# Graph convolution with whole float32 products in place of split ones

## The diff under test

The operands of the four products of the convolution are no longer split. `x`, the adjacency, both weights and the three results in between stay whole in float32, and each `mm3` of the convolution becomes one float32 `pe.matmul`. Only the output of `gcn3`, which the LSTM steps read, is still split. With that go the splits of x and of three small weights, and VectorE's low parts of `gcn0` to `gcn2`. TensorE waits for the copy of ScalarE alone, where it waited for both parts. `gcn1`'s output is put into `h_f`, and ScalarE waits for the norm of the lane's unit before (`x1_kept`) ahead of it. VectorE's low parts of the LSTM weights are made behind other events. TensorE's order of events is the same.

```diff
+        mid_f = [[g[:, j * LC:(j + 1) * LC] for g in gate_all] for j in range(2)]
...
+        LOW_BEHIND = {("gcn", 3, 0): (0, 1, 2, 3), ("cell", 0, 0): (4,), ("gcn", 3, 1): (5,),
+                      ("low", 1, 0): (6,)}
...
-            for name, (hi, _) in splits:
-                copy(hi, raw[name]).then_inc(weights_hi, 1)
...
-                if what == "split":
-                    act.wait_ge(x_loaded[lane], rr * 16 + 16)
-                    copy(x_r[lane][0], x_in[lane]).then_inc(x_hi[lane], 1)
...
-                        if n == 0 or n == 2:
-                            copy(mid_r[lane][0][:, cols], sums).then_inc(gcn_hi[lane], 1)
+                        if n == 0:
+                            copy(mid_f[0][lane][:, cols], sums).then_inc(gcn_hi[lane], 1)
                         elif n == 1:
-                            nc.scalar.activation(h_r[lane][0][:, cols], sums, ACT.Relu).then_inc(gcn_hi[lane], 1)
+                            if half == 0:
+                                wait_if(act, x1_kept[lane], rr)
+                            nc.scalar.activation(h_f[lane][:, cols], sums, ACT.Relu).then_inc(gcn_hi[lane], 1)
+                        elif n == 2:
+                            copy(mid_f[1][lane][:, cols], sums).then_inc(gcn_hi[lane], 1)
...
-                if what == "split":
-                    dve.wait_ge(x_hi[lane], rr + 1)
-                    nc.vector.tensor_tensor(x_r[lane][1], x_in[lane], f32(x_r[lane][0]), ALU.subtract)\
-                      .then_inc(x_lo[lane], 1)
...
-                        if n == 0 or n == 2:
-                            nc.vector.tensor_tensor(mid_r[lane][1][:, cols], sums, f32(mid_r[lane][0][:, cols]),
-                                                    ALU.subtract).then_inc(gcn_lo[lane], 1)
-                        elif n == 1:
-                            nc.vector.scalar_tensor_tensor(out=h_r[lane][1][:, cols], in0=sums, scalar=0.0,
-                                                           in1=f32(h_r[lane][0][:, cols]), op0=ALU.max,
-                                                           op1=ALU.subtract).then_inc(gcn_lo[lane], 1)
...
-            pe.wait_ge(weights_lo, 3)
...
                         if n == 0:
-                            pe.wait_ge(x_lo[lane], rr + 1)
+                            pe.wait_ge(x_loaded[lane], rr * 16 + 16)
                         else:
                             pe.wait_ge(gcn_hi[lane], rr * 8 + 2 * (n - 1) + half + 1)
-                            pe.wait_ge(gcn_lo[lane], rr * 8 + 2 * (n - 1) + half + 1)
                         if n == 1:
...
-                            ins = mm3(pe, out, wg0_r, cut(mid_r[lane], half * HALF, (half + 1) * HALF), start=False)
+                            ins = pe.matmul(out, wg0_f, mid_f[0][lane][:, half * HALF:(half + 1) * HALF], start=False,
+                                            stop=True)
                         else:
...
-                            src = (x_r, None, h_r, mid_r)[n][lane]
-                            moving = wg1_r if n == 2 else adjT_r
+                            src = (x_in, None, h_f, mid_f[1])[n][lane]
+                            moving = wg1_f if n == 2 else adjT_f
                             for b in range(LB // 2):
                                 at = half * HALF + b * P
-                                ins = mm3(pe, out[:, b * P:(b + 1) * P], cut(src, at, at + P), moving, start=n != 2,
-                                          stop=n != 2 or b == LB // 2 - 1)
+                                ins = pe.matmul(out[:, b * P:(b + 1) * P], src[:, at:at + P], moving, start=n != 2,
+                                                stop=n != 2 or b == LB // 2 - 1)
```

More of the change, by code:

```diff
@@ L54 @@
 ACT_ORDER = """
[L55 to L79, removed]
@@ L80 @@
-gcn1_13 gcn3_12 split_14 gcn2_13 gates0_12 tanh0_12 gcn0_14 gcn3_13 gcn1_14 gates0_13 gates1_12 tanh0_13 tanh1_12
+gcn0_0 gcn0_1 gcn1_0 gcn1_1 gcn0_2 gcn2_0 gcn1_2 gcn3_0 gcn2_1 gates0_0 tanh0_0 gcn3_1 gates1_0 gates0_1 tanh1_0
+tanh0_1 gates1_1 gcn2_2 tanh1_1 gates2_0 tanh2_0 gcn3_2 gates2_1 gates0_2 tanh2_1 tanh0_2 gates1_2 tanh1_2 gates3_0
+tanh3_0 gates3_1 gates4_0 tanh3_1 tanh4_0 gates2_2 tanh2_2 gates5_0 gates4_1 tanh5_0 tanh4_1 gates3_2 tanh3_2
+gates5_1 tanh5_1 gates6_0 gates4_2 tanh6_0 tanh4_2 gates6_1 gates7_0 tanh6_1 tanh7_0 gates5_2 gates7_1 tanh5_2
@@ new lines @@
+tanh7_1 gates8_0 tanh8_0 gates6_2 tanh6_2 gates9_0 tanh9_0 gates8_1 gates7_2 tanh8_1 tanh7_2 gates10_0 tanh10_0
+gates9_1 tanh9_1 gates8_2 tanh8_2 gates10_1 gates9_2 tanh10_1 tanh9_2 gcn0_3 gcn1_3 gates10_2 tanh10_2 gcn2_3
+gcn0_4 gcn1_4 gcn3_3 gcn2_4 gates0_3 tanh0_3 gcn0_5 gcn3_4 gcn1_5 gates0_4 gates1_3 tanh0_4 tanh1_3 gates1_4 gcn2_5
+tanh1_4 gates2_3 tanh2_3 gcn3_5 gates2_4 gates0_5 tanh2_4 tanh0_5 gates1_5 tanh1_5 gates3_3 tanh3_3 gates3_4
+gates4_3 tanh3_4 tanh4_3 gates2_5 tanh2_5 gates5_3 gates4_4 tanh5_3 tanh4_4 gates3_5 tanh3_5 gates5_4 tanh5_4
@@ new lines @@
+gates6_3 gates4_5 tanh6_3 tanh4_5 gates6_4 gates7_3 tanh6_4 tanh7_3 gates5_5 gates7_4 tanh5_5 tanh7_4 gates8_3
+tanh8_3 gates6_5 tanh6_5 gates9_3 tanh9_3 gates8_4 gates7_5 tanh8_4 tanh7_5 gates10_3 tanh10_3 gates9_4 tanh9_4
+gates8_5 tanh8_5 gates10_4 gates9_5 tanh10_4 tanh9_5 gcn0_6 gcn1_6 gates10_5 tanh10_5 gcn2_6 gcn0_7 gcn1_7 gcn3_6
+gcn2_7 gates0_6 tanh0_6 gcn0_8 gcn3_7 gcn1_8 gates0_7 gates1_6 tanh0_7 tanh1_6 gates1_7 gcn2_8 tanh1_7 gates2_6
+tanh2_6 gcn3_8 gates2_7 gates0_8 tanh2_7 tanh0_8 gates1_8 tanh1_8 gates3_6 tanh3_6 gates3_7 gates4_6 tanh3_7
@@ new lines @@
+tanh4_6 gates2_8 tanh2_8 gates5_6 gates4_7 tanh5_6 tanh4_7 gates3_8 tanh3_8 gates5_7 tanh5_7 gates6_6 gates4_8
+tanh6_6 tanh4_8 gates6_7 gates7_6 tanh6_7 tanh7_6 gates5_8 gates7_7 tanh5_8 tanh7_7 gates8_6 tanh8_6 gates6_8
+tanh6_8 gates9_6 tanh9_6 gates8_7 gates7_8 tanh8_7 tanh7_8 gates10_6 tanh10_6 gates9_7 tanh9_7 gates8_8 tanh8_8
+gates10_7 gates9_8 tanh10_7 tanh9_8 gcn0_9 gcn1_9 gates10_8 tanh10_8 gcn2_9 gcn0_10 gcn1_10 gcn3_9 gcn2_10 gates0_9
+tanh0_9 gcn0_11 gcn3_10 gcn1_11 gates0_10 gates1_9 tanh0_10 tanh1_9 gates1_10 gcn2_11 tanh1_10 gates2_9 tanh2_9
@@ new lines @@
+gcn3_11 gates2_10 gates0_11 tanh2_10 tanh0_11 gates1_11 tanh1_11 gates3_9 tanh3_9 gates3_10 gates4_9 tanh3_10
+tanh4_9 gates2_11 tanh2_11 gates5_9 gates4_10 tanh5_9 tanh4_10 gates3_11 tanh3_11 gates5_10 tanh5_10 gates6_9
+gates4_11 tanh6_9 tanh4_11 gates6_10 gates7_9 tanh6_10 tanh7_9 gates5_11 gates7_10 tanh5_11 tanh7_10 gates8_9
+tanh8_9 gates6_11 tanh6_11 gates9_9 tanh9_9 gates8_10 gates7_11 tanh8_10 tanh7_11 gates10_9 tanh10_9 gates9_10
+tanh9_10 gates8_11 tanh8_11 gates10_10 gates9_11 tanh10_10 tanh9_11 gcn0_12 gcn1_12 gates10_11 tanh10_11 gcn2_12
@@ L81 @@
+gcn0_13 gcn1_13 gcn3_12 gcn2_13 gates0_12 tanh0_12 gcn0_14 gcn3_13 gcn1_14 gates0_13 gates1_12 tanh0_13 tanh1_12
 gates1_13 gcn2_14 tanh1_13 gates2_12 tanh2_12 gcn3_14 gates2_13 gates0_14 tanh2_13 tanh0_14 gates1_14 tanh1_14
@@ L84 @@
 gates5_14 gates7_13 tanh5_14 tanh7_13 gates8_12 tanh8_12 gates6_14 tanh6_14 gates9_12 tanh9_12 gates8_13 gates7_14
-tanh8_13 tanh7_14 gates10_12 tanh10_12 gates9_13 tanh9_13 gates8_14 tanh8_14 split_15 gates10_13 gates9_14 tanh10_13
+tanh8_13 tanh7_14 gates10_12 tanh10_12 gates9_13 tanh9_13 gates8_14 tanh8_14 gates10_13 gates9_14 tanh10_13
 tanh9_14 gcn0_15 gcn1_15 gates10_14 tanh10_14 gcn2_15 gcn3_15 gates0_15 tanh0_15 gates1_15 tanh1_15 gates2_15
@@ L90 @@
 DVE_ORDER = """
[L91 to L125, removed]
@@ L141 @@
-norm_15
+gcn3_0 cell0_0 hidden0_0 gcn3_1 low0_0 cell1_0 cell0_1 hidden1_0 hidden0_1 low1_0 low0_1 cell1_1 hidden1_1 cell2_0
+low1_1 hidden2_0 gcn3_2 low2_0 cell2_1 cell0_2 hidden2_1 hidden0_2 low2_1 low0_2 cell1_2 hidden1_2 cell3_0 low1_2
+hidden3_0 low3_0 cell3_1 cell4_0 hidden3_1 hidden4_0 cell2_2 low4_0 low3_1 hidden2_2 cell5_0 low2_2 cell4_1
+hidden5_0 hidden4_1 low5_0 low4_1 cell3_2 hidden3_2 cell5_1 low3_2 hidden5_1 low5_1 cell6_0 cell4_2 hidden6_0
+hidden4_2 low6_0 low4_2 cell6_1 cell7_0 hidden6_1 hidden7_0 low6_1 low7_0 cell5_2 cell7_1 hidden5_2 hidden7_1
@@ new lines @@
+low5_2 cell8_0 low7_1 hidden8_0 low8_0 cell6_2 hidden6_2 cell9_0 low6_2 hidden9_0 cell8_1 low9_0 cell7_2 hidden8_1
+hidden7_2 low8_1 low7_2 cell10_0 hidden10_0 cell9_1 residual_0 hidden9_1 statistics_0 cell8_2 low9_1 hidden8_2
+norm_0 low8_2 cell10_1 cell9_2 hidden10_1 hidden9_2 residual_1 low9_2 statistics_1 cell10_2 norm_1 hidden10_2
+residual_2 statistics_2 gcn3_3 norm_2 cell0_3 hidden0_3 low0_3 gcn3_4 cell0_4 cell1_3 hidden0_4 hidden1_3 low0_4
+low1_3 cell1_4 hidden1_4 cell2_3 low1_4 hidden2_3 gcn3_5 low2_3 cell2_4 cell0_5 hidden2_4 hidden0_5 low2_4 low0_5
@@ new lines @@
+cell1_5 hidden1_5 cell3_3 low1_5 hidden3_3 low3_3 cell3_4 cell4_3 hidden3_4 hidden4_3 cell2_5 low4_3 low3_4
+hidden2_5 cell5_3 low2_5 cell4_4 hidden5_3 hidden4_4 low5_3 low4_4 cell3_5 hidden3_5 cell5_4 low3_5 hidden5_4
+low5_4 cell6_3 cell4_5 hidden6_3 hidden4_5 low6_3 low4_5 cell6_4 cell7_3 hidden6_4 hidden7_3 low6_4 low7_3 cell5_5
```

(86 more changed lines are left out.)

23 lines of the change are left out of this document (5 added, 18 removed).

## What the kernel has to compute

```python
h = relu(einsum('ts,bsh->bth', adj, x @ Wg0 + bg0))
h = relu(einsum('ts,bsh->bth', adj, h @ Wg1 + bg1))
for p in range(1, 5):                       # windows of p steps
    last = lstm_last(Wih[p-1], Whh[p-1], bih[p-1], bhh[p-1], windows(h, p))
    h[:, p-1::p, :] = last
x = layernorm(x + h)
# then attention masked by adj, a graph layer with two batch norms,
# and a graph layer with three weight matrices, each with a layer norm
```

## Where the time went without the edit

| what | value |
| --- | --- |
| median of three runs | 1471.7 us |
| span of the profiled execution | 1471.6 us |
| TensorE (PE) busy, whole span | 1373.1 us (93%) |
| VectorE (DVE) busy, whole span | 1113.8 us (76%) |
| ScalarE (ACT) busy, whole span | 1002.0 us (68%) |
| first layer | until about 715 us |
| 140 to 200 us, where a round's convolution falls | PE 56.68, DVE 47.08, ACT 33.35 us busy, granted clock 0.91 |
| 170 to 180 us inside it | granted clock 0.57 |
| start to start of `float32r` matmuls of 512 columns at 185 us | 0.23 us |
| DVE, low part of 512 columns (L1007, L1010) | 0.69 us each |
| DVE, low part of x, 1024 columns (L998) | 1.22 us each |
| ACT, high part of x, 1024 columns (L782) | 1.05 us each |

### Its profile

One profiled execution on the slowest core, in us unless ns is written; L12 is line 12 of the kernel. 1 busy time (PEld: TensorE's weight loads), 2 busy tenths in 40 slices (PEclk: granted clock), 3 DMA queues, 4 the chain that ended last, 5 costly groups with the idle time before them and its releaser, 6 DMA issues.

```text
span 1471.6 us, 28043 instructions
## 1 busy us (share of the span) xinstructions
PE 1373.1 (93%) x9268; PEld 1095.2 (74%) x9268; DVE 1113.8 (76%) x2527; ACT 1002.0 (68%) x1923; POOL 321.4 (22%) x620
## 2 busy tenths in 40 slices
...
GB/s 110 1 1 3 43 1 1 15 30 1 1 30 15 1 16 30 1 1 32 1 0 8 31 22 21 29 21 21 21 29 23 22 0 0 37 87 91 89 90 51
DMA packets 19520, 37.65 MB, mean 26 GB/s; under 512 B 3312, under 2 KB 4848, under 8 KB 19312
## 3 DMA queue, kind: packets, MB, share of 16 engines
...
## 4 chain that ended last, share of the span: by engine, by line
PE 76%; DVE 14%; ACT 6%; issue 2%; POOL 1%; DMA 0%; SPq 0%; ACTq 0%; DVEq 0%; POOLq 0%
PE banks L406 13%; PE banks L407 13%; PE banks L408 13%; PE banks L1542 6%; PE banks L1549 6%; PE banks L1460 4%; PE banks L1509 4%; ACT early_scratch L827 3%; PE banks L1440 2%; PE banks L1454 2%; DVE x_all L521 2%; PE banks L1472 2%; PE banks L1433 2%; PE banks L1436 2%; PE banks L1484 2%
## 5 line engine op out<-in xcount | busy, mean ns | idle before, releaser
L406 PE MATMUL banks<-early_rounded 128*128 128x256 f32 (+3 forms) x1424 | 456.7, 321 | 42.0 <-DVE early_rounded L1048 26.5
L407 PE MATMUL banks<-early_rounded 128*128 128x256 f32 (+3 forms) x1424 | 454.9, 319 | 0.0
L408 PE MATMUL banks<-early_rounded 128*128 128x256 f32 (+3 forms) x1424 | 454.1, 319 | 0.0
L827 ACT ACTIVATE early_scratch<-banks,consts 128x256 f32<-128x256 f32 (+2 forms) x624 | 309.4, 566 | 107.9 <-PE banks L408 100.3
L406 PEld LDWEIGHTS banks<-early_rounded 128*128 128x128 f32 x1424 | 280.8, 197 | 64.3 <-issue 26.4
L407 PEld LDWEIGHTS banks<-early_rounded 128*128 128x128 f32 x1424 | 280.6, 197 | 15.3
L408 PEld LDWEIGHTS banks<-early_rounded 128*128 128x128 f32 x1424 | 280.8, 197 | 13.9
L682 POOL CAST early_rounded<-early_scratch 128x512 fp32r<-128x512 f32 (+2 forms) x160 | 89.0, 569 | 538.5 <-DVE early_scratch L1043 538.5
L782 ACT ACTIVATE attention_scratch<-banks 128x512 f32<-128x512 f32 x256 | 142.6, 595 | 67.7 <-PE banks L1460 49.7
L834 ACT ACTIVATE early_scratch<-early_scratch 128x512 f32<-128x512 f32 (+2 forms) x176 | 86.5, 518 | 56.2 <-DVE early_scratch L1034 44.5
L1043 DVE TENSOR_TENSOR early_scratch<-early_scratch 128x512 f32<-128x512 f32 (+2 forms) x176 | 92.0, 542 | 40.4 <-ACT early_scratch L834 36.6
...
## 6 DMA issues: line engine op xcount, KB each, us to landing
...
```

The source lines that it names most:

```text
L406: pe.matmul(out, wt[0], mv[0], start=start, stop=False)
L407: pe.matmul(out, wt[1], mv[0], start=False, stop=False)
L408: return pe.matmul(out, wt[0], mv[1], start=False, stop=stop)
L827: nc.scalar.activation(gate_f[lane][gate][:, 0:cols], bank(bank_set("lstm", n, unit), gate)[:, 0:cols], ACT.Tanh if gate == G else ACT.Sig ...
```

## Timing with the edit

Faster: a run takes 4.8% less time than it did.

The changed kernel took 1401.1 us (median of four runs, 1400.5 to 1402.0) against 1471.9 us for the kernel before beside it: a ratio of 0.952, 95% interval 0.951 to 0.953, or 70.7 us less.

A forecast was written before the change was run, and what follows sets the result against it. The prediction took TensorE to bound the first layer and summed 1471.7 - 33 (products) - 12 (waits) - 5 (start, end, weight split) - 4 (clock) = 1418 us, with a range of 1393 to 1443 us.

The forecast's parts named there:

- TensorE bounds the layer: First layer: TensorE, busy 668.0 of 695 us with unchanged order, sets the span, so what it is spared shortens it.
- The narrow products: The convolution's 384 products of 128 columns: 0.336 us split, 0.23 us as float32, 41 us removed.
- The wide product: The convolution's 512-column product: 0.95 us as float32 against 3 x 0.23 us split, about 8 us added for 32 halves.
- TensorE's net saving of 33 us: First layer's convolution on TensorE: 41 us removed at 128 columns, 8 us added at 512 columns, net -33 us.
- Waits, 12 us of the 13.8 us of idle time ahead of the narrow matmuls: TensorE's 13.8 us idle ahead of the 128-column matmuls, released by low parts that vanish; 12 us taken as gain.
- Another 5 us for the start, the end and the weight split: Shorter chain of the first and last unit, and the weight split at the start: 5 us less.
- The clock, 4 us: First layer's granted clock, 0.57 behind a stretch with small gaps: fewer gaps give 4 us, possibly 20 or nothing.
- The way to a slower time: Convolution: float32 weight loads don't hide, clock stays lower over gaps; 1475 us or more; slower by over 0.3%: chance 0.05.

## Review

### Why the prediction was right on the side and the range, and low on the size

**Main cause.** The kernel is 70.7 us faster because TensorE, which bounds the first layer, has less to do and because it no longer stands still for VectorE's low parts of the convolution and no longer drops to half clock behind that wait. With only the products changed to float32 and all splits and waits kept, the kernel took 1446.2 us (25.5 us less than before); with only the splits and their waits gone it took 1442.7 us (29.2 us less). The last 16 us come only with both: with the splits kept, the faster products raised TensorE's idle time in the four rounds from 14.4 to 33.7 us, and with the splits gone as well it was 9.1 us.

**TensorE bounds the layer, so what it is spared shortens the span: right.** The start of the first layer up to unit 0's residual went from 144.6 to 120.6 us, each of four rounds of three units from 132.8 to 120.8 us on average, and TensorE was busy for 118.5 of 120.7 us of such a round after the change. But it held only because VectorE was relieved in the same stroke. With the splits kept, a faster TensorE waited more: its idle time in a round grew from 3.6 to 8.4 us.

**The narrow products cost 0.336 us before and 0.23 us after: right.** They take 0.224 us. The price at this width goes by the instruction, not by the column: `float32r` matmuls of 128 columns start every 0.112 us, and those of 256 columns nearly as often, as TensorE's timeline of the kernel before shows:

```profile
184.17 0.27 PE L407 MATMUL banks<-early_rounded 128*128 128x128 f32 x1
184.28 0.27 PE L408 MATMUL banks<-early_rounded 128*128 128x128 f32 x1
...
268.31 0.28 PE L408 MATMUL banks<-early_rounded 128*128 128x256 f32 x1
268.43 0.28 PE L406 MATMUL banks<-early_rounded 128*128 128x256 f32 x1
```

A float32 product is two instructions of 0.112 us, a split one three. The Trainium skill, in "FP8 and Floating Point Precision", section "TensorE Precision Notes", counts four passes for true float32. Counted in passes, four against three, the change would have made every product of the convolution a third dearer. The trace agrees with that ratio only at 512 columns, where float32 costs 0.86 to 0.95 us and three split matmuls 0.69 us; at 128 columns the measurement decides, 0.224 against 0.336 us.

**The wide product costs 8 us more: right in sign, too large.** With this product alone split again the kernel took 1395.9 us, 5.3 us less than the changed one. Its price had been read from the one attention product that took 0.95 us; its neighbour in the same timeline of the kernel before took 0.86 us from its start to the next row's:

```profile
839.02 1.02 PE L1433 MATMUL banks<-attention_scratch,wqkv 128*128 128x512 f32 x2
839.88 0.60 PE L1460 MATMUL banks<-consts,attention_scratch 128*128 128x128 f32 x4
```

**TensorE's net saving of 33 us: right.** Between the run without splits but with split matmuls and the changed kernel a round differs by 126.7 - 120.8 = 5.9 us; for 16 units that is 5.9 x 16 / 3 = 32 us.

**Waits, 12 us of the 13.8 us of idle time ahead of the narrow matmuls: right, though not all of it reached the time.** That idle time fell to 0.6 us. The stretches up to unit 0's residual, from there to unit 12's and on to unit 15's, first of the kernel before and then of the one after (us, TensorE busy, weight loads, VectorE, ScalarE, GpSimd, clock), give the idle time of the whole layer:

```profile
0.00:144.57 144.57, 127.82 (x730) 117.28 (x731) 85.75 (x157) 88.59 (x173) 18.43 (x40) 0.94 0.08 29
144.57:675.86 531.29, 516.85 (x3351) 479.08 (x3350) 412.55 (x914) 357.52 (x708) 86.84 (x132) 0.97 0.05 13
675.86:765.23 89.37, 64.69 (x389) 57.69 (x388) 53.69 (x144) 39.07 (x80) 12.02 (x17) 0.90 0.05 13
...
0.00:120.61 120.61, 108.45 (x652) 97.07 (x653) 70.06 (x137) 84.84 (x167) 16.54 (x37) 1.00 0.09 34
120.61:603.80 483.19, 474.10 (x3039) 431.31 (x3038) 354.33 (x830) 345.72 (x696) 86.53 (x132) 1.00 0.05 14
603.80:691.47 87.67, 62.77 (x363) 55.37 (x362) 49.00 (x137) 38.11 (x79) 12.05 (x17) 0.90 0.05 14
```

It fell from 56 to 46 us, by 10 us, because other waits grew: ahead of the LSTM matmuls, for VectorE's low parts there, it rose from 6.2 to 9.0 us over the four rounds. Among the removed waits the one for x's low part was the dearest. Put back alone, together with the making of that part, it cost 21.5 of 29.2 us with split matmuls. With float32 matmuls it cost 27.3 us together with ScalarE's high parts of x and of the small weights, whose share wasn't run apart.

**Another 5 us for the start, the end and the weight split: not shown by itself.** The start gave 24.0 us and the end 1.7 us, but the start holds cheaper products, waits and clock together.

**The clock, 4 us: the step that failed.** It was named and sized at 4 us, "it could be 20 or nothing". In slices of 5 us, what the granted clock lacked to 1, up to unit 15's residual, adds up to 30.7 us before and 8.6 us after, so 22 us came back: 8.6 us at the start and 13.7 us in the four rounds, while the end kept its 8.5 us. The rounds of the kernel before bear out this way of counting: the one that lacked 5.2 us took 134.4 us, the one that lacked 1.7 us took 131.2 us. In the rounds the clock fell to 0.50 behind TensorE's wait of 1.06 us for x's low part in every round, and with the low parts gone it stayed at 1.00 through all of them, even with the split matmuls. With x's low part put back there, TensorE waited 1.39 us for it in every round, and in three of the four its clock fell again: its matmuls went from one in 0.11 us to one in 0.21 us a microsecond later. At the start there is one more slow stretch that the clock's column doesn't show. TensorE's timeline of the kernel before, where it ends:

```profile
27.41 0.63 PE L406 MATMUL banks<-early_rounded 128*128 128x512 f32 x1
27.84 0.63 PE L407 MATMUL banks<-early_rounded 128*128 128x512 f32 x1
...
28.79 0.40 PE L406 MATMUL banks<-early_rounded 128*128 128x512 f32 x1
29.02 0.39 PE L407 MATMUL banks<-early_rounded 128*128 128x512 f32 x1
```

and of the kernel after, its first products:

```profile
10.57 5.74 PE L1328 MATMUL banks<-consts,early_scratch 128*128 128x128 f32 x32 [0.56 <-DMA early_scratch<-in_x_dram]
16.06 0.48 PE L1318 MATMUL banks<-early_rounded 128*128 128x512 f32 x1
```

Before, matmuls of 512 columns start every 0.43 us up to 28.3 us and every 0.23 us from there, and those of 128 columns every 0.21 us from 13.2 us on: 15 us at half rate. After, 32 instructions take 5.49 us, where 0.21 us each would be 6.8 and 0.11 us each 3.6: about 4 us at half rate. Half of the difference, some 5 us, is gained at the start on top of the 22 us. So the clock gave about 27 us, an estimate from these sums, where the prediction had 4. With 32 us for the products and 10 us of idle time that makes 69 of the 72 us between the two profiled executions. Against the prediction the clock gave 23 us more, the waits and the start some 7 us less and the products 1 us less; that is 15 of the 17 us by which the time came out lower. The Trainium skill, in "TensorE: Matmul & The Clock Gate", section "What's actually happening", has the gate at either half or full rate, 1.2 or 2.4 GHz; the rows agree, 0.50 and 1.00 in the slices, and 0.43 against 0.23 us between the same matmuls.

**The way to a slower time, weight loads of float32 products that don't hide: it didn't happen.** Products of 0.224 us and 118.5 us busy of 120.7 us leave no room for it.
